# Four engines' order lists of a transformer layer written anew, DVE's operations apart from the head of GpSimd's

**Trace summary.** The page is one execution under the profiler, slowest core; times in us unless marked ns, Lnnn a source line. Parts: engine busy times, 40 slices in busy tenths (PEclk is TensorE's granted clock), DMA queues, the critical chain, the costliest instruction groups (busy, mean ns, idle before and its releaser), DMA issues.

```text
span 109.9 us, 2296 instructions; the slowest of 8 cores (109.1 to 109.9 us)
## 1 busy us (share of the span) xinstructions
PE 100.7 (92%) x782; PEld 64.2 (58%) x782; DVE 88.9 (81%) x264; ACT 80.5 (73%) x165; POOL 61.6 (56%) x72
## 2 busy tenths in 40 slices
PE   4959989999999999999999998999999999999840
PEld 1425857864773556544444866746776685766730
DVE  0367999999968695938869877888999879999880
ACT  4011577678973789999992899998998998998700
POOL 6942000004020496998476923599499999978600
PEclk9999999999999999999999999999999999999999
DMA  1789998700000000000000000000000000000003
GB/s 48 82 255 322 368 286 267 303 21 3 6 0 0 0 0 6 0 3 0 0 0 0 6 0 0 3 0 6 0 0 0 0 0 6 3 0 3 0 0 96
DMA packets 2748, 5.74 MB, mean 52 GB/s; under 512 B 672, under 2 KB 2096, under 8 KB 2480
## 3 DMA queue, kind: packets, MB, share of 16 engines
q1 hardware_dynamic: 2736, 5.60, 17.4%
HBM read 5.33 MB, written 0.26 MB: 51 GB/s over the span
## 4 chain that ended last, share of the span: by engine, by line
PE 82%; DVE 5%; DMA 4%; ACT 3%; issue 2%; POOL 0%; SPq 0%; DVEq 0%; ACTq 0%
PE ps_s L636 19%; PE ps_o L568 9%; PE ps_s L554 8%; PE ps_m L689 7%; PE ps_m L528 5%; PE ps_s L507 4%; DMA X<-x 4%; PE ps_x L689 4%; PE ps_s L528 3%; PE ps_m L526 2%; PE ps_o L689 2%; PE ps_o L644 2%; PE ps_x L540 2%; PE ps_x L621 2%; PE ps_s L526 1%
## 5 line engine op out<-in xcount | busy, mean ns | idle before, releaser
L426 POOL TENSOR_SCALAR low<-low 128x512 f32<-128x512 f32 x16 | 26.9, 1679 | 7.0 <-ACT low L800 6.1
L756 ACT ACTIVATE probs<-ps_s 128x512 f32<-128x512 f32 x40 | 21.6, 601 | 1.6 <-PE ps_s L554 1.2
L411 POOL TENSOR_SCALAR_AFFINE_SELECT probs<-probs 128x512 f32<-128x512 f32 x16 | 10.4, 662 | 21.4 <-ACT probs L756 21.3
L636 PE MATMUL ps_s<-x2hl,gu_hi 128*128 128x512 f16 (+2 forms) x96 | 20.9, 308 | 0.5 <-ACT low L800 0.3
L939 DVE TENSOR_REDUCE negmax<-ps_m 128x1 f32<-128x512 f32 (+3 forms) x30 | 18.0, 634 | 2.9 <-PE ps_m L528 2.8
L791 ACT ACTIVATE glu<-ps_s,gate_b,w_neg 128x512 f32<-128x512 f32 (+2 forms) x24 | 15.1, 635 | 1.1 <-PE ps_s L636 1.0
L800 ACT ACTIVATE low<-ps_s,up_b,w_neg 128x512 f32<-128x512 f32 (+2 forms) x24 | 14.8, 636 | 0.7 <-PE ps_s L636 0.5
L636 PE MATMUL ps_s<-x2hl,gu_lo 128*128 128x512 f16 (+2 forms) x48 | 14.5, 308 | 0.0
L401 POOL TENSOR_SCALAR gu_hi<-gu_s,w_scale 128x512 f16<-128x512 f32 x8 | 12.9, 1620 | 1.8 <-DVE w_scale L924 1.6
L554 PE MATMUL ps_s<-Qs,Ks 128*128 128x512 bf16 x40 | 13.6, 380 | 0.0
L1019 DVE SCALAR_TENSOR_TENSOR acts<-low,glu 128x512 f32<-128x512 f32 x16 | 11.7, 733 | 1.5 <-POOL low L426 0.9
(11 more groups left out here) (174 smaller groups left out, 188.6 us busy)
## 6 DMA issues: line engine op xcount, KB each, us to landing
gu_s<-gate_up SPq DMA_DIRECT2D x1, 2048.0 KB, 15.3
dn_s<-down SPq DMA_DIRECT2D x1, 1024.0 KB, 15.6
selq_s<-sel_q SPq DMA_DIRECT2D x1, 768.0 KB, 8.6
con<-consts SPq DMA_DIRECT2D x1, 384.5 KB, 6.0
X<-x SPq DMA_DIRECT2D x2, 128.0 KB, 3.4
con_a<-consts_a SPq DMA_DIRECT2D x1, 256.0 KB, 6.8
out<-y_out SPq DMA_DIRECT2D x4, 64.0 KB, 1.6
selk_s<-sel_k SPq DMA_DIRECT2D x1, 192.0 KB, 6.7
```

The costliest lines, as they stand in the source:

```text
L426: pool.first(g.tensor_scalar(low[:, e % RING], low[:, e % RING], 2 * LIMIT, None, ALU.min)).then_inc(clip_done, 1)
L636: last = pe.first(mm(bank[:, at], w[:, e, which, :], x2hl[:, xp, at], start=(k == 0), stop=(k == 2)))
L756: act.first(a.activation(probs[:, slot(t, j), kk, half, :], ps_s[:, s % SCORE_BANKS, :], ACT.Exp)).then_inc(exp_done, 1)
```

**Timings so far.**

| what | before |
|---|---|
| time, median of 3 runs | 111.28 us (111.16 to 111.48) |
| span of the profiled execution, slowest core | 109.9 us (all cores 109.1 to 109.9) |
| PE busy | 100.7 us, 92% |
| DVE busy | 88.9 us, 81% |
| ACT busy | 80.5 us, 73% |
| POOL (GpSimd) busy | 61.6 us, 56% |

**Computes.**

```python
# per core: x (512, 128); 16 heads of 8, 4 key-value heads; 16 experts of 128, top 4
def layer(x):
    h = layernorm(x)
    q, k, v = rope(h @ wq), rope(h @ wk), h @ wv          # keys and values shared by groups of heads
    attn = softmax(causal(q @ k.T * HEAD_DIM ** -0.5))
    x = x + (attn @ v) @ wo
    h = layernorm(x)
    logits = h @ router_w + router_b
    w = softmax(top4(logits)) scattered to 16 experts      # zero elsewhere
    gu = einsum("th,ehf->tef", h, gate_up_proj) + gate_up_bias
    gate, up = minimum(gu[..., ::2], 7), clip(gu[..., 1::2], -7, 7)
    act = (up + 1) * gate * sigmoid(1.702 * gate)
    return x + einsum("te,teh->th", w, einsum("tei,eih->teh", act, down_proj) + down_bias)
```

**Patch.** The four lists are permuted. Nothing is added or removed: filler products keep their number too, but some stand elsewhere. GpSimd takes the causal cuts in fours and the high weight halves in fours, all eight of them ahead of the clips of the experts; before, the halves of `hi.5`, `hi.6` and `hi.7` stood among the second norms and the clips. TensorE takes experts 4 to 13 in longer stretches: `D.0` to `D.3`, nine gate and up products, `D.4` to `D.7`, seven products, `D.8` to `D.11`. ScalarE and DVE follow this with their lists. Each job is the same function as before.

```diff
--- before.py
+++ after.py
@@ -61,46 +61,46 @@
 
 TILES = (3, 2, 1, 0)
 TENSOR_ORDER = """
-idle.0.2 idle.0.7 xt.B q.B xt.A r.B k q.A r.A idle.0.3 v idle.0.6 K.0 pr.B.0 pr.B.1 idle.0.2 K.1 M.0.0 M.0.1 idle.0.1 M.0.2
-pr.B.2 pr.B.3 pr.B.4 M.0.3 pr.B.5 M.0.4 pr.B.6 M.0.5 M.0.6 pr.B.7 pr.A.0 pr.A.1 M.0.7 pr.A.2 M.1.0 pr.A.3 pr.A.4 M.1.1 pr.A.5
-M.1.2 T.0 M.1.3 pr.A.6 M.1.4 pr.A.7 M.1.5 M.1.6 S.0.3.0 S.0.3.1 M.1.7 S.0.0.0 M.2.0 S.0.0.1 M.2.1 S.0.1.0 M.2.2 S.0.1.1 M.2.3
-T.1 S.0.2.0 M.2.4 S.0.2.1 M.2.5 gr.0 M.2.6 S.1.3.0 M.2.7 gr.1 S.1.3.1 M.3.0 M.3.1 S.1.0.0 S.1.0.1 gr.2 gr.3 M.3.2 M.3.3 S.1.1.0
-S.1.1.1 M.3.4 M.3.5 flip V.0.0 spread V.0.1 T.2 M.3.6 S.1.2.0 M.3.7 S.1.2.1 M.4.0 S.2.2.0 M.4.1 S.2.2.1 S.2.0.0 M.4.2 M.4.3
-S.2.0.1 S.2.1.0 T.3 V.0.2 V.0.3 T.4 S.2.1.1 M.5.0 M.5.1 S.3.2.0 M.5.2 S.3.2.1 S.3.0.0 M.5.3 S.3.0.1 M.6.0 S.3.1.0 M.6.1 M.7.0
-S.3.1.1 S.4.1.0 S.4.1.1 T.5 V.1.0 T.6 V.1.1 S.4.0.0 oT.0 S.4.0.1 M.7.1 S.5.1.0 S.5.1.1 onT.0 V.1.2 S.5.0.0 y.0 S.5.0.1 S.6.0.0
-oT.1 S.6.0.1 T.7 V.2.0 onT.1 S.7.0.0 x2.0 V.2.1 y.1 S.7.0.1 idle.3.2 oT.2 idle.3.7 idle.3.3 onT.2 x2.1 V.3.0 y.2 U.0.0 G.0.0
-U.1.0 oT.3 U.2.0 G.1.0 lg.0 onT.3 G.2.0 x2.2 y.3 G.3.0 U.3.0 U.0.1 G.0.1 lg.2 G.1.1 U.1.1 lg.1 idle.4.5 x2.3 idle.4.2 U.2.1
-U.3.1 G.2.1 U.0.2 lg.3 G.3.1 G.0.2 U.1.2 idle.4.4 rT.0 U.2.2 G.1.2 U.3.2 G.2.2 U.4 rT.1 U.5 bi.0 bi.1 G.3.2 rT.2 G.4 rT.3 bi.2
-bi.3 D.0 G.5 D.1 G.6 D.2 U.6 D.3 U.7 G.7 G.8 D.4 U.8 G.9 D.5 U.9 G.10 U.10 D.6 D.7 U.11 D.8 G.11 U.12 G.12 D.9 U.13 D.10 G.13
-U.14 D.11 G.14 D.12 U.15 G.15 D.13 D.14 D.15
+idle.0.2 idle.0.7 idle.0.3 xt.B q.B xt.A r.B k q.A r.A idle.0.6 v K.0 pr.B.0 pr.B.1 K.1 idle.0.2 M.0.0 M.0.1 M.0.2 pr.B.2
+pr.B.3 pr.B.4 pr.B.5 M.0.3 M.0.4 pr.B.6 pr.B.7 M.0.5 M.0.6 pr.A.0 pr.A.1 M.0.7 pr.A.2 M.1.0 pr.A.3 pr.A.4 M.1.1 pr.A.5 T.0
+M.1.2 M.1.3 pr.A.6 pr.A.7 M.1.4 M.1.5 S.0.3.0 S.0.3.1 M.1.6 idle.0.1 M.1.7 S.0.0.0 S.0.0.1 S.0.1.0 M.2.0 M.2.1 S.0.1.1 M.2.2
+T.1 S.0.2.0 S.0.2.1 M.2.3 M.2.4 gr.0 M.2.5 gr.1 M.2.6 M.2.7 S.1.3.0 M.3.0 S.1.3.1 gr.2 S.1.0.0 S.1.0.1 M.3.1 gr.3 M.3.2 M.3.3
+S.1.1.0 S.1.1.1 flip M.3.4 M.3.5 S.1.2.0 spread V.0.0 T.2 V.0.1 S.1.2.1 M.3.6 S.2.2.0 M.3.7 S.2.2.1 M.4.0 S.2.0.0 M.4.1
+S.2.0.1 M.4.2 S.2.1.0 S.2.1.1 M.4.3 M.5.0 T.3 V.0.2 V.0.3 T.4 S.3.2.0 S.3.2.1 M.5.1 M.5.2 M.5.3 S.3.0.0 S.3.0.1 S.3.1.0 M.6.0
+M.6.1 M.7.0 S.3.1.1 S.4.1.0 S.4.1.1 T.5 V.1.0 T.6 V.1.1 S.4.0.0 oT.0 S.4.0.1 M.7.1 S.5.1.0 S.5.1.1 onT.0 V.1.2 S.5.0.0 S.5.0.1
+S.6.0.0 y.0 oT.1 S.6.0.1 T.7 V.2.0 onT.1 V.2.1 y.1 x2.0 S.7.0.0 S.7.0.1 idle.3.2 oT.2 idle.3.7 onT.2 idle.3.3 x2.1 y.2 V.3.0
+lg.0 G.0.0 G.1.0 oT.3 U.0.0 U.1.0 onT.3 x2.2 G.2.0 G.3.0 y.3 U.2.0 U.3.0 idle.4.5 G.0.1 G.1.1 lg.1 U.0.1 U.1.1 idle.4.2 x2.3
+lg.2 G.2.1 G.3.1 U.2.1 U.3.1 idle.4.4 lg.3 U.0.2 G.0.2 G.1.2 U.1.2 U.2.2 rT.0 G.2.2 rT.1 U.3.2 U.4 G.3.2 bi.1 bi.0 G.4 G.5
+rT.2 rT.3 U.5 bi.2 bi.3 D.0 D.1 D.2 D.3 U.6 G.6 G.7 U.7 U.8 G.8 G.9 U.9 U.10 D.4 D.5 D.6 D.7 G.10 G.11 U.11 U.12 G.12 G.13
+U.13 D.8 D.9 D.10 D.11 U.14 U.15 G.14 D.12 G.15 D.13 D.14 D.15
 """.split()
 
 SCALAR_ORDER = """
-xc.B xc.A k0 q0.B k1 q1.B vv Kl.0 q0.A pr.B.0 pr.B.1 Kl.1 pr.B.2 pr.B.3 q1.A pr.B.4 pr.B.5 pr.B.6 pr.B.7 pr.A.0 pr.A.1 pr.A.2
+xc.B xc.A q0.B k0 k1 q1.B vv Kl.0 q0.A pr.B.0 pr.B.1 Kl.1 q1.A pr.B.2 pr.B.3 pr.B.4 pr.B.5 pr.B.6 pr.B.7 pr.A.0 pr.A.1 pr.A.2
 pr.A.3 pr.A.4 pr.A.5 mT.0 pr.A.6 pr.A.7 E.0.3.0 E.0.3.1 E.0.0.0 E.0.0.1 E.0.1.0 mT.1 E.0.1.1 E.0.2.0 E.0.2.1 E.1.3.0 E.1.3.1
-E.1.0.0 E.1.0.1 E.1.1.0 E.1.1.1 mT.2 E.1.2.0 E.1.2.1 E.2.2.0 E.2.2.1 E.2.0.0 mT.3 E.2.0.1 E.2.1.0 mT.4 E.2.1.1 E.3.2.0 E.3.2.1
-E.3.0.0 E.3.0.1 E.3.1.0 oc.0 E.3.1.1 mT.5 E.4.1.0 mT.6 E.4.1.1 E.4.0.0 E.4.0.1 E.5.1.0 onT.0 E.5.1.1 oc.1 E.5.0.0 E.5.0.1
-E.6.0.0 mT.7 E.6.0.1 E.7.0.0 onT.1 x2.0 oc.2 E.7.0.1 x2.1 onT.2 oc.3 RU.0.0 RG.0.0 RU.1.0 RU.2.0 RG.1.0 onT.3 x2.2 RG.2.0 lexp.0
-RG.3.0 RU.3.0 RG.0.1 RU.0.1 RG.1.1 RU.1.1 x2.3 RU.2.1 RU.3.1 RG.2.1 RU.0.2 RG.3.1 RU.1.2 lexp.1 RG.0.2 RU.2.2 RU.3.2 lexp.2
-RG.1.2 RG.2.2 lexp.3 rT.0 rT.1 GL.0 rT.2 rT.3 GL.1 RG.3.2 GL.2 RG.4 GL.3 RU.4 GL.4 RG.5 RU.5 RG.6 GL.5 RU.6 RG.7 RU.7 GL.6 RU.8
-RG.8 GL.7 GL.8 RG.9 RU.9 GL.9 RG.10 RU.10 RU.11 GL.10 RG.11 GL.11 RG.12 GL.12 RU.12 RU.13 RG.13 RU.14 GL.13 RG.14 GL.14 RU.15
-RG.15 GL.15
+E.1.0.0 E.1.0.1 E.1.1.0 E.1.1.1 E.1.2.0 mT.2 E.1.2.1 E.2.2.0 E.2.2.1 E.2.0.0 E.2.0.1 E.2.1.0 E.2.1.1 mT.3 mT.4 E.3.2.0 E.3.2.1
+oc.0 E.3.0.0 E.3.0.1 E.3.1.0 E.3.1.1 mT.5 mT.6 E.4.1.0 E.4.1.1 E.4.0.0 E.4.0.1 E.5.1.0 E.5.1.1 onT.0 oc.1 E.5.0.0 E.5.0.1
+E.6.0.0 mT.7 onT.1 E.6.0.1 oc.2 x2.0 E.7.0.0 E.7.0.1 onT.2 x2.1 oc.3 RG.0.0 RG.1.0 lexp.0 RU.0.0 RU.1.0 onT.3 x2.2 RG.2.0
+RG.3.0 RU.2.0 RU.3.0 RG.0.1 RG.1.1 RU.0.1 lexp.1 x2.3 RU.1.1 RU.2.1 RG.2.1 RG.3.1 RU.3.1 RU.0.2 RG.0.2 RU.1.2 RU.2.2 lexp.2
+RG.1.2 rT.0 rT.1 RG.2.2 lexp.3 RG.3.2 RU.3.2 GL.0 GL.1 rT.2 rT.3 GL.2 GL.3 RU.4 RU.5 RG.4 RG.5 GL.4 GL.5 RU.6 RG.6 RG.7 RU.7
+RU.8 RG.8 GL.6 GL.7 GL.8 RG.9 GL.9 RU.9 RU.10 RG.10 RG.11 RU.11 GL.10 GL.11 RU.12 RG.12 RG.13 RU.13 GL.12 GL.13 RU.14 RU.15
+RG.14 GL.14 RG.15 GL.15
 """.split()
 
 VECTOR_ORDER = """
-st.B av.B st.A av.A xn.B xn.A qc.B qs.B qa.B kc ka qc.A kl ql.B k2 qs.A q2.B qa.A Kh.0 ql.A Kh.1 M.0.0 M.0.1 M.0.2 M.0.3 q2.A
-M.0.4 M.0.5 M.0.6 M.0.7 M.1.0 cut.0 M.1.1 M.1.2 M.1.3 M.1.4 M.1.5 M.1.6 M.1.7 M.2.0 cut.1 M.2.1 M.2.2 M.2.3 M.2.4 M.2.5 M.2.6
-M.2.7 M.3.0 M.3.1 wm M.3.2 M.3.3 M.3.4 wtop M.3.5 cut.2 wsq M.3.6 M.3.7 wsc M.4.0 cut.3 M.4.1 M.4.2 M.4.3 cut.4 M.5.0 M.5.1
-M.5.2 M.5.3 cut.5 M.6.0 M.6.1 cut.6 M.7.0 on.0 M.7.1 cut.7 lo.0 x1.0 on.1 x2n.0 lo.1 x1.1 on.2 x2n.1 lo.2 lo.3 lo.4 x1.2 on.3
-x2n.2 lg.0 x1.3 lo.5 x2n.3 lg.1 cs.0 x2l.3 cs.1 rt.0 lg.2 lg.3 rt.1 cs.2 cs.3 rt.2 bi.0 rt.3 bi.1 AC.0 bi.2 AC.1 bi.3 AC.2 AD.0
-AC.3 AD.1 AD.2 AC.4 AD.3 lo.6 AC.5 AD.4 AC.6 AD.5 AC.7 lo.7 AC.8 AD.6 AD.7 AC.9 AC.10 AD.8 AD.9 AC.11 AD.10 AC.12 AD.11 AC.13
-AD.12 AC.14 AD.13 AC.15 AD.14 AD.15
+st.B av.B st.A av.A xn.B xn.A qc.B qs.B qa.B kc ka qc.A kl ql.B k2 qs.A q2.B qa.A Kh.0 ql.A Kh.1 M.0.0 M.0.1 q2.A M.0.2 M.0.3
+M.0.4 M.0.5 M.0.6 M.0.7 M.1.0 cut.0 M.1.1 M.1.2 M.1.3 M.1.4 M.1.5 M.1.6 M.1.7 cut.1 M.2.0 M.2.1 M.2.2 M.2.3 M.2.4 M.2.5 M.2.6
+M.2.7 M.3.0 M.3.1 wm M.3.2 M.3.3 wtop M.3.4 cut.2 wsq wsc M.3.5 M.3.6 M.3.7 M.4.0 cut.3 M.4.1 M.4.2 M.4.3 M.5.0 cut.4 lo.0
+lo.1 M.5.1 M.5.2 M.5.3 M.6.0 cut.5 M.6.1 cut.6 M.7.0 lo.2 lo.3 on.0 lo.4 M.7.1 cut.7 x1.0 on.1 x2n.0 x1.1 on.2 x2n.1 x1.2 lo.5
+lg.0 x2n.2 on.3 cs.0 lo.6 x1.3 x2n.3 lg.1 lg.2 rt.0 x2l.3 cs.1 rt.1 lg.3 cs.2 cs.3 rt.2 rt.3 bi.0 bi.1 AC.0 AC.1 bi.2 bi.3
+AC.2 AC.3 AD.0 AD.1 AC.4 AD.2 lo.7 AD.3 AC.5 AC.6 AC.7 AD.4 AC.8 AD.5 AD.6 AC.9 AD.7 AC.10 AC.11 AD.8 AD.9 AC.12 AD.10 AC.13
+AD.11 AD.12 AC.14 AD.13 AC.15 AD.14 AD.15
 """.split()
 
 POOL_ORDER = """
-pw.B pw.A ones sel.0.0.0 sel.0.0.1 sel.0.1.0 root sel.0.1.1 hi.0 sel.1.0.0 hi.1 bl sel.1.0.1 sel.1.1.0 hi.2 hi.3 sel.1.1.1
-sel.2.0.0 hi.4 sel.2.0.1 sel.2.1.0 pad rs.0 sel.2.1.1 sel.3.0.0 sel.3.0.1 sel.3.1.0 rs.1 sel.3.1.1 x2l.0 x2l.1 hi.5 rs.2 x2l.2
-rs.3 MN.0 MN.1 MN.2 MN.3 hi.6 MN.4 MN.5 hi.7 MN.6 MN.7 MN.8 MN.9 MN.10 MN.11 MN.12 MN.13 MN.14 MN.15
+pw.B ones pw.A pad bl sel.0.0.0 sel.0.0.1 sel.0.1.0 sel.0.1.1 root hi.0 hi.1 hi.2 hi.3 sel.1.0.0 sel.1.0.1 sel.1.1.0 sel.1.1.1
+hi.4 hi.5 hi.6 hi.7 sel.2.0.0 sel.2.0.1 sel.2.1.0 sel.2.1.1 rs.0 sel.3.0.0 sel.3.0.1 rs.1 sel.3.1.0 sel.3.1.1 x2l.0 x2l.1 rs.2
+x2l.2 rs.3 MN.0 MN.1 MN.2 MN.3 MN.4 MN.5 MN.6 MN.7 MN.8 MN.9 MN.10 MN.11 MN.12 MN.13 MN.14 MN.15
 """.split()
```

**Effect.** Run time went up by 1.4%.

The changed kernel takes 113.04 us (median of 4 runs, 112.97 to 113.13), the kernel before 111.26 us beside it (111.16 to 111.48): 1.45% slower, ratio 1.0145 with a 95% interval of 1.0108 to 1.0182. The forecast was 110.8 us, between 109.3 and 112.4. In some executions, whatever the kernel, the cores of a die show a lower granted clock and take longer; medians are over all executions, ratios over the others.

What follows compares the result with a forecast made beforehand. The prediction took TensorE to bound the kernel and summed 0.4 + 0.4 - 0.3 = 0.5 us less, for a forecast of 110.8 us, between 109.3 and 112.4.

Steps and rivals of the forecast that it cites:

- TensorE bounds the kernel, and what can be won is its short waits: Whole kernel: TensorE busy 100.7 of 109.9 us; only its short waits on three engines and their losses running together can be won.
- One meeting of DVE and GpSimd less on the path, 0.4 us: DVE's activation at 96.74, 1.07 us beside a GpSimd clip against 0.67: perhaps one such meeting off the path, 0.4 us less.
- The third tile's deviation no longer waits for a high half, 0.4 us: At 60.87, `hi.5` runs 2.00 us ahead of this deviation; moved earlier, norm and next gate and up products come 0.4 us sooner.
- A later projection and the table load, 0.3 us more: Last tile's `y.3` one gate product later, table load and two gates ahead of tiles 2 and 3's routes: 0.3 us more.
- The long stretches on TensorE cost little: Experts: five more products of 0.65 us ahead of `D.8`, ending near 95.5; DVE's 11.6 us of work then ends at 107.1.
- The way to the other side: Before `D.8`, ScalarE or the ring of four activations delays products 1.4 us, DVE can't catch up: 112.7 us; slower given 0.35.

**Why the prediction was wrong.**

**The main cause.** The new list of GpSimd runs its high halves of the weights four in a row, 6.20 us from 36.21 and 6.47 us from 46.08, over the stretch in which DVE's reductions and cuts of the score maxima release TensorE. A cut is two short operations on 8 columns, a cast and a subtraction, from SBUF to SBUF. They are held up beside GpSimd's rows: the ten between 36 and 58 us take 4.87 us in place of 2.27, and the low halves of the weights on DVE 965 ns each, where 768 are left with short high halves. DVE becomes the chain between 37 and 50 us, busy for 9.86 of 10 us from 40 to 50, and TensorE falls to 8.50 of 10. With the high halves cut to 8 of 128 columns and every list left as changed, the ten operations took 2.62 us and the kernel 111.25 us, 0.9981 of the kernel before, in place of 113.04. With GpSimd's new list alone put into the kernel before it took 115.70 us, 3.8% more. The causal cuts were not what was late: in the changed kernel the last one of the third tile ends at 55.35 us, the values that need it start at 57.21, and between 36 and 62 us the profile shows no wait of TensorE for GpSimd. From the turn of the third group's maxima on TensorE (`T.2`) to the last tile's turned inputs (`x2.3`), short high halves take 1.82 us off with the new lists (33.53 to 31.71 us), and nothing with the old ones (31.44 and 31.60).

**TensorE bounds the kernel, and what can be won is its short waits.** Right of the kernel before, and the step that failed: it was carried over to the new lists unasked. In the kernel before, DVE had 3.57 us to spare on paper between 40 and 50 us, but its chain of maxima did not, and once DVE has no wait left a delay there reaches TensorE. The slack of a stretch is in the wait ahead of one operation (1.33 us ahead of the maximum `M.5.0`), not in the busy share.

**One meeting of DVE and GpSimd less on the path, 0.4 us.** The forecast rested on an activation of DVE that took 1.07 us beside the start of a clip on GpSimd, and 0.67 us otherwise. These rows were read rightly, and then the sign of the change was assumed. It was never counted how many of DVE's operations would now meet a row of GpSimd's. They met more: 2.6 us more in the ten short operations alone. This is the term of the sum that was mis-signed. Among the activations themselves nothing was won: the sixteen take 733 ns in the mean before and 735 after.

**The third tile's deviation no longer waits for a high half, 0.4 us.** So it was: the wait fell from 0.48 to 0.09 us. But the operation itself took 0.98 us in place of 0.56, beside a low half on DVE, so the gain was given back on the spot.

**A later projection and the table load, 0.3 us more.** Behind the last tile's turned inputs, where the table load and the routes stand, it was not seen: from there to the last down product the two kernels take 37.57 and 37.65 us. The projection stands ahead of them, and there 0.3 us can't be told apart: with short high halves the new lists reach these inputs at 67.15 us and the old ones at 66.77, and the old ones with whole high halves at 67.36.

**The long stretches on TensorE cost little.** Right. Put alone into the kernel before they gave 111.45 us, ratio 1.0007 (0.9981 to 1.0033). In the changed kernel expert 8's down product ended at 97.40 us, later than the 95.5 said, since all was about 1.6 us late by then, and from there to the end of DVE's last addition it took 11.56 us (to 108.96), against 11.6 said.

**The way to the other side.** The strongest rival, by which ScalarE or the ring of activations holds up the experts' products, named 112.7 us. That is close to what was measured, but by luck: it laid the loss to the experts, where there was none.

**What looked like the cause and was not.** Two low halves of the weights stand in DVE's chain of maxima in the new lists and show 1.85 us in it. The five low halves moved alone into the kernel before cost 2.0 us (113.45 against 111.45 us). Yet in the changed kernel, taken out of the chain, they gave 0.6 us at most (112.41 us), and put back to their old places nothing (113.43 us). With short high halves the two cost nothing, as they end 0.32 us ahead of TensorE's next product. The changed order has a wait at just that place; in the kernel before it lies one operation earlier. How much of the 1.8 us each high half or causal cut accounts for was not separated, nor how much comes by the ten short operations and how much by the low halves. The full time of the old lists with short high halves was spoilt by its clock, so only its stretch ahead of the experts is used.

**What to carry to other kernels.**

When an order list is moved, read for each operation of the bounding chain what the neighbour engine runs beside it, not only what it waits for: 2.6 us more in ten operations of 8 columns outweighed every wait that was saved. Rows of GpSimd operations, long or short, are best kept away from short casts and two-input operations of DVE on the chain; beside reductions from PSUM they took nothing from DVE here. And moving one part alone can cost as much as the whole change and still not be its cause: the new lists had a gap where the old ones had none.

**What the runs showed of the hardware.**

DVE's reductions from PSUM were not stretched: 652 ns in the mean of ten beside GpSimd's rows in the changed kernel, 657 with the high halves short. By the Trainium skill ("SBUF — State Buffer", section "Who interferes with whom") a `tensor_reduce` never contends with GpSimd, while a cast and a `tensor_tensor` with both inputs in SBUF may; by that rule, the trace agrees.

A long high half does not hold DVE up throughout. In the kernel before, both operations of a cut ran inside one without loss, DVE's timeline and GpSimd's:

```profile
40.91 0.17 DVE L944 CAST mcast<-negmax 128x8 bf16<-128x8 f32 x1
41.11 0.17 DVE L946 TENSOR_TENSOR mcast<-negmax,mcast 128x8 bf16<-128x8 f32 x1
```

```profile
40.33 1.56 POOL L401 TENSOR_SCALAR gu_hi<-gu_s,w_scale 128x512 f16<-128x512 f32 x1
```

The losses lie around the starts of GpSimd's operations. The third of four high halves starts at 39.31 us (36.21 and two times 1.55, an estimate). Around it the cast of 0.55 us, which ends at 39.36, and the subtraction from 39.40 to 40.02 lose 0.38 and 0.45 us against the usual 0.17. The pair at 48.95 and 49.24, of 0.25 and 0.62 us, loses 0.53 us beside the second row of high halves. The cast of 2.75 us stands beside four causal cuts of 0.6 us each, which start one behind another, and loses 0.65 us for each. So a start in a row costs 0.5 to 0.8 us here, an estimate from these rows alone. The same page of the Trainium skill (section "SBUF: two separate sides") has the shared ports held for the whole instruction; the two operations of 0.17 us inside a high half of 1.56 us differ from that, as far as the profile's times of GpSimd, which are rough, can be trusted, and the measurement decides.
